# Gated cross-attention block, one core: logits alternate with the values' product in four parts, GpSimd scales half of the rows, and slot and fill run in another order

## The chip, the core and the metric

The kernel runs on one core of a Trainium2 chip. The metric is device time in microseconds (us) for one launch that computes all 64 batches. TensorE is called PE, its weight loads PEld, VectorE DVE, ScalarE ACT, GpSimd POOL; SP issues most of the DMAs. The kernel before took 286.74 us in the median of three runs (286.05 to 289.85).

## The reference

For each of 64 batches, x is 256 x 256 (positions by features), ctx is 77 x 256, and everything is float32:

```python
def _L0_xattn_ref(query, memories, mask, W, b):
    q = jnp.einsum('bsd,od->bso', query, W) + b
    add_mask = (1.0 - mask.astype(q.dtype)) * NEG
    attn_logits = jnp.einsum('bqd,bkd->bqk', q, memories) + add_mask
    attn_weights = jax.nn.softmax(attn_logits, axis=-1)
    return jnp.einsum('bqk,bkd->bqd', attn_weights, memories)
def _L0_ffn_ref(x, weight):
    return jnp.einsum('bsi,oi->bso', x, jnp.sign(weight))
x = x + jnp.tanh(g_xattn[0]) * _L0_xattn_ref(_layernorm(x), ctx_1024, mask, W, b)
x = x + jnp.tanh(g_ffn[0]) * _L0_ffn_ref(_layernorm(x), L0_ffn_weight)
```

## The kernel before

One batch's 256 rows lie on 128 partitions, two rows each (T = 2). W is folded into the keys: `m_sb` is W times the keys of a pair of batches, so the logits are one product of the normalised, transposed x with `m_sb`.

The engines run hand-written streams that meet only at semaphores. Each stream is a pipeline of slots, one for each batch t: eight slots written out, a loop over the middle 48 with eight slots in its body, and eleven written out at the end. Nothing reorders the work: within an engine it runs in the order of the code. In slot t:

- SP moves the scaled rows of batch t+2 from `xs` to `xs_r` by DMA (L282; a copy that gives them the type that PE transposes faster; batches 4 to 59), then issues the load of x of batch t+5 (L245), in even slots the loads of ctx, mask and the four `ctx_sq` pieces (keys of a pair in blocks of 32) for batches t+4 and t+5 (L256, L250, L274), and last the store of batch t-3 (L303).
- POOL makes 1/sqrt(variance) of the first norm of batch t+3 by a power (L324 adds epsilon, L329 the power), and its shift (L338, L340), adds the second half of the rows of the result of batch t-3 (L367), makes the same power and `c2` for the second norm of batch t-2 (L378), and the mask term of batch t+1 (L332).
- ACT copies `p_t` (transposed probabilities of t-1, L448), scales the second half of the feed-forward result of t-3 (L455), copies `x1_hi` of t-2 (L462), makes the exponentials of t (L467), copies `m_sb` (L406) and `x_t` of t+1 (L431), and scales both halves of the rows of t+3 into `xs` (L393).
- DVE makes the statistics of x1 of t-2 (L493), the reciprocal of the sums of t-1 (L558), the first half of the result of t-3 (L566), `c1` (L577), mask and row maximum of the logits of t (L580), `x1_lo` of t-2 (L588), `x1` of t-1 (L596), the statistics of x of t+4 (L493), and in odd slots the 32 x 32 transposes of the keys of a pair (L611).
- PE transposes the probabilities of t-1 (L693), alternates the four logits matmuls of t (L710) with the four transposes of x1 of t-2 (L716), multiplies the probabilities of t-1 with the values (L729), makes half of `m_sb` (L633), transposes x of t+1 (L669; L672 where the rows weren't moved), and runs the feed-forward product of t-2 with the high and the low part of x1 (L747).

A float32 matmul with float32 operands is issued as two passes, so the trace counts it twice; a transpose is one. Before the first slot, PE runs transposes of the identity as a warm-up, DVE centres the query weights, and after slot 0 it prepares the signs of the feed-forward weights (`sign_weights`), all of it in one piece.

## Time and profile before

| | |
|---|---|
| three runs, us | 286.74 (median), 286.05, 289.85 |
| the profiled execution's own time, us | 289.21 |
| its span in the profile, us | 287.4 |
| PE busy | 275.1 us, 96% |
| PEld busy | 263.6 us, 92% |
| DVE busy | 248.2 us, 86% |
| ACT busy | 244.6 us, 85% |
| POOL busy | 214.3 us, 75% |
| DMA | 63.83 MB, mean 222 GB/s |
| mean granted clock of PE | 0.988 |

Busy times overlap between engines, and an instruction's record begins before the end of the one ahead of it on the same engine, so what an instruction costs its engine is the difference between its start and the next one's. Matmuls last longer in the record than they hold PE. The 1.8 us between span and own time lie outside of what the profile shows.

### The profile page before, as it was taken

To read this page: it belongs to the slowest core of one execution; us is meant where nothing else is said; L and a number is where in the kernel's file an instruction comes from. 1 tells how busy PE (TensorE), PEld (TensorE's weight loads), DVE (VectorE), ACT (ScalarE), POOL (GpSimd) and SP (SyncE) were. 2 spreads that over 40 slices of the span, in tenths; PEclk is the share of its full clock that TensorE was granted. 3 is DMA by queue.
4 is the path that set the end of the run, shared out by engine and by line. 5 is a ranking of instruction groups with operands and counts; after the bars stand their busy time and mean duration, and the time that the engine had idled before them with its cause. 6 is when DMAs were issued, how large, how long until landed. Compare 5 with 4: busy or idle time off the path is not lost.

```text
span 287.4 us, 9372 instructions
## 1 busy us (share of the span) xinstructions
PE 275.1 (96%) x2222; PEld 263.6 (92%) x2222; DVE 248.2 (86%) x815; ACT 244.6 (85%) x709; POOL 214.3 (75%) x585
## 2 busy tenths in 40 slices
PE   7789999999999999999999999999999999999982
PEld 6678999999999999999999999999999999999961
DVE  3386999899899999999999999999999999998882
ACT  1568999989899999999999999999999999998742
POOL 2445788878788887888888888888888878886543
PEclk9979999999999999999999999999999999999997
DMA  5815777688977887787788778788878888851212
GB/s 186 250 48 145 238 256 242 190 258 250 291 243 255 252 255 253 233 267 246 247 260 259 251 243 270 233 261 239 264 255 243 263 253 246 265 181 73 76 65 81
DMA packets 61762, 63.83 MB, mean 222 GB/s; under 512 B 24688, under 2 KB 38064, under 8 KB 61744
## 3 DMA queue, kind: packets, MB, share of 16 engines
q1 hardware_dynamic: 60896, 63.10, 70.4%
q10 hardware_dynamic: 848, 0.53, 0.6%
q8 instruction: 7, 0.11, 0.2%
q14 instruction: 11, 0.09, 0.1%
HBM read 32.15 MB, written 16.78 MB: 170 GB/s over the span
## 4 chain that ended last, share of the span: by engine, by line
PE 80%; DMA 5%; SPq 3%; ACT 3%; issue 3%; DVE 3%; POOL 2%; POOLq 0%; DVEq 0%; ACTq 0%
PE ffn_ps L747 20%; PE pv_ps L729 17%; PE l_ps L710 14%; PE ctx_ps L633 10%; PE x1t_ps L716 8%; PE xt_ps L669 5%; PE pt_ps L693 4%; DMA x_in<-in_x_dram 3%; DMA ctx_sq<-in_ctx_dram 2%; ACT xs L393 2%; SPq L274 1%; PE xt_ps L672 1%; DVE x_lo L588 1%; POOL rstd L329 1%; DVE st L493 1%
## 5 line engine op out<-in xcount | busy, mean ns | idle before, releaser
L329 POOL TENSOR_TENSOR rstd<-ve,minus_half 128x2 f32<-128x2 f32 x128 | 88.9, 695 | 10.0
L710 PE MATMUL l_ps<-m_sb,x_t 128*128 128x77 f32 x512 | 77.7, 255 | 0.8 <-ACT m_sb L406 0.5
L710 PEld LDWEIGHTS l_ps<-m_sb,x_t 128*128 128x128 f32 x512 | 74.6, 191 | 1.5 <-ACT x_t L431 0.8
L716 PE MATMUL x1t_ps<-ident,x 128*128 128x128 f32 x256 | 68.8, 273 | 0.0
L393 ACT ACTIVATE xs<-x_in,shift,rstd 128x256 f32<-128x256 f32 x126 | 68.1, 590 | 0.1
L729 PE MATMUL pv_ps<-ctx_v,p_t 77*128 77x256 f32 x256 | 67.0, 384 | 1.0 <-ACT p_t L448 1.0
L747 PE MATMUL ffn_ps<-wf_t,x_hi 128*128 128x256 f32 x256 | 55.6, 299 | 3.3 <-DVE x_lo L588 3.2
L596 DVE SCALAR_TENSOR_TENSOR x<-pv_ps,c,x_in 128x256 f32<-128x256 f32 x128 | 55.5, 475 | 0.7 <-PE pv_ps L729 0.7
L588 DVE TENSOR_TENSOR x_lo<-x1t_ps,x_hi 128x512 fp32r<-128x512 f32 x64 | 44.2, 691 | 13.7 <-ACT x_hi L462 10.8
L367 POOL TENSOR_TENSOR y<-ffn_scaled,x 128x256 f32<-128x256 f32 x64 | 46.5, 726 | 9.5 <-ACT ffn_scaled L455 9.3
L493 DVE BATCH_NORM_STATS2 st<-x_in 128x6 f32<-128x512 f32 x64 | 45.1, 705 | 7.5 <-DMA x_in<-in_x_dram 7.4
L747 PE MATMUL ffn_ps<-wf_t,x_lo 128*128 128x256 f32 x256 | 50.8, 280 | 0.0
L729 PEld LDWEIGHTS pv_ps<-ctx_v,p_t 77*128 77x128 f32 x256 | 43.9, 191 | 5.2 <-ACT p_t L448 1.6
L462 ACT ACTIVATE x_hi<-x1t_ps 128x512 fp32r<-128x512 f32 x64 | 38.2, 597 | 12.0 <-PE x1t_ps L716 11.8
L467 ACT ACTIVATE prob<-neg_l,neg_max 128x77 f32<-128x77 f32 x128 | 44.5, 351 | 3.6 <-DVE neg_max L580 3.6
L716 PEld LDWEIGHTS x1t_ps<-ident,x 128*128 128x128 f32 x256 | 47.2, 185 | 0.0
L633 PEld LDWEIGHTS ctx_ps<-ctx_t,wq_c 128*128 128x128 f32 x256 | 41.5, 192 | 5.3 <-issue 1.3
L633 PE MATMUL ctx_ps<-ctx_t,wq_c 128*128 128x154 f32 x256 | 44.9, 297 | 1.3 <-ACT ctx_t L400 1.3
L493 DVE BATCH_NORM_STATS2 st<-x 128x6 f32<-128x512 f32 x64 | 43.5, 680 | 0.2
L747 PEld LDWEIGHTS ffn_ps<-wf_t,x_hi 128*128 128x128 f32 x256 | 38.6, 188 | 4.8 <-DVE x_lo L588 4.8
L324 POOL TENSOR_TENSOR ve<-st,eps 128x2 f32<-128x2 f32 x128 | 24.9, 195 | 24.2 <-DVE st L493 23.2
L431 ACT ACTIVATE x_t<-xt_ps 128x512 f32<-128x512 f32 x64 | 38.2, 597 | 1.0 <-PE xt_ps L672 0.5
(53 smaller groups left out, 427.4 us busy)
## 6 DMA issues: line engine op xcount, KB each, us to landing
x_in<-in_x_dram SPq DMA_DIRECT2D x64, 256.0 KB, 2.9
out_dram<-y SPq DMA_DIRECT2D x64, 256.0 KB, 2.5
xs_r<-xs SPq DMA_DIRECT2D x56, 256.0 KB, 2.3
ctx_v<-in_ctx_dram SPq DMA_DIRECT2D x32, 154.0 KB
mask_in<-in_mask_BxSxS_ik_dram SPq DMA_DIRECT2D x32, 154.0 KB, 3.4
ctx_sq<-in_ctx_dram SPq DMA_DIRECT2D x116, 40.0 KB, 2.2
wq_raw<-in_L_xattn_W_dram ACTq DMA_DIRECT2D x1, 256.0 KB, 4.0
wf_raw<-in_L_ffn_weight_dram ACTq DMA_DIRECT2D x1, 256.0 KB, 5.1
```

The lines of the kernel that those rows point to most:

```text
L329: pool.tensor_tensor(res[:, i], ve[:, i], minus_half[:], ALU.pow).then_inc(res_done, 1)
L367: pool.tensor_tensor(y[:, i, T - 1], ffn_scaled[:, (r - 3) % 2], x1[:, i, T - 1], ALU.add).then_inc(y_last_done, 1)
L393: act.activation(xs[:, n % R, j], x_in[:, n % N, j], ACT.Identity, scale=rstd1[:, n % R, j:j + 1], bias=shift1[:, n % R, j:j + 1]).then_in ...
L467: ins = act.activation(prob[:, r % 2, j], neg_l[:, r % 2, j], ACT.Exp, scale=-1.0, bias=neg_max[:, r % R, j:j + 1], accum_out=prob_sum[:, ...
L493: dve.bn_stats(st[:, k].rearrange("p j s -> p (j s)"), src[:, i].rearrange("p j d -> p d j")).then_inc(done, 1)
L588: dve.tensor_tensor(x1_lo[:, r % 2], x1t_ps[:], x1_hi[:, r % 2].bitcast(F32), ALU.subtract).then_inc(lo_done, 1)
L596: ins = dve.scalar_tensor_tensor(out=x1[:, i, j], in0=pv_ps[:, j], scalar=c1[:, i, j:j + 1], in1=x_in[:, (r - 1) % N, j], op0=ALU.mult, op ...
L633: ins = pe.matmul(ctx_ps[:, 0:2 * K], wq_c[:, o, c * P:(c + 1) * P], ctx_t[:, pair, o, 0:2 * K], start=(o == 0), stop=(o == C - 1))
L710: ins = pe.matmul(l_ps[:, j * K:(j + 1) * K], x_t[:, r % 2, c, j * P:(j + 1) * P], m_sb[:, c, r % R], start=(c == 0), stop=(c == C - 1))
L716: ins = pe.transpose(x1t_ps[:, c, j * P:(j + 1) * P], x1[:, (r - 2) % R, j, c * P:(c + 1) * P], ident[:])
L729: ins = pe.matmul(pv_ps[:, j], p_t[:, (r - 1) % 2, j * P:(j + 1) * P], ctx_v[:, i], start=True, stop=True)
L747: ins = pe.matmul(ffn_ps[j][:, 0:D], part[:, r % 2, c, j * P:(j + 1) * P], wf_t[:, c], start=(n == 0 and c == 0), stop=(n == 1 and c == C ...
```

## The change

- PE: in slot t the four logits matmuls of batch t alternate with the product of probabilities and values of batch t-1, which is now four matmuls of 128 columns instead of two of 256. The transposes of x of t+1 come next and then `m_sb`. The feed-forward product of t-2 is split: its high part runs ahead of the transposes of the probabilities, now those of batch t itself, and of x1, now of batch t-1; its low part ends the slot.
- ACT: exponentials, `x_t`, `p_t`, `m_sb`, `x1_hi`, `ffn_scaled`, in this order, each as early in the slot as PE's new order makes its input. It scales only the first half of the rows. The attention gate is applied as the scale of the copy of `p_t`, so `c1` is gone from DVE.
- POOL: one addition and one power of 2 x 2 columns serve both norms; it scales the second half of the rows (`scale_last`) at the end of its slot.
- DVE: result of t-3, `x1_lo`, transposes of keys, reciprocal, logits, then x1 of t-1 and at once its statistics, for which it waits for its own x1, then the statistics of x.
- SP: the move into `xs_r` stands behind the loads, and waits for both halves.
- Fill: logits of batches 0 and 1 are both made in slot 0, batches 0 and 1 are transposed in halves that ACT and DVE copy, the exponential's table is loaded first, ACT adds up half of the query weights, feed-forward weights are loaded later and their signs made in two pieces in slot 1, x of batch 2 is loaded ahead of the first mask, and the 32 x 32 route for the keys begins with batch 6 instead of 4.

```diff
+            def scale_last(n):
...
+                j = T - 1
+                pool.tensor_scalar(xs[:, n % R, j], x_in[:, n % N, j], rstd[:, norm1_at(n), 0, j:j + 1],
+                                   shift1[:, n % R, j:j + 1], ALU.mult, ALU.add).then_inc(xs1_done, 1)
...
+                if kinds.start < kinds.stop:
+                    power(r % R, kinds, t + 4)
+                    pool.wait_ge(rstd_done, t + 4)
...
+                    dve.wait_ge(x1_done, t)
+                    at_least(dve, ve_done, t + 1)
+                    moments(x1, i, norm2_at(r - 1), 1, stats2_done)
...
                 for j in range(T):
                     for c in range(C):
-                        if exists(t0, r - 2):
-                            ins = pe.transpose(x1t_ps[:, c, j * P:(j + 1) * P],
-                                               x1[:, (r - 2) % R, j, c * P:(c + 1) * P], ident[:])
+                        if exists(t0, r - 1):
+                            ins = pe.matmul(pv_ps[:, j, c * P:(c + 1) * P], p_t[:, (r - 1) % 2, j * P:(j + 1) * P],
+                                            ctx_v[:, i, c * P:(c + 1) * P], start=True, stop=True)
...
+                if exists(t0, r):
+                    pe.wait_ge(exp_done, t + 1)
+                    at_least(pe, pt_done, t)
+                    for j in range(T):
+                        ins = pe.transpose(pt_ps[0:K, j * P:(j + 1) * P], prob[:, r % 2, j], ident[:])
```

How the instructions stand on three engines, in a slot in the middle of the program. PE before, from the last logits matmul of a slot to the transposes of the probabilities (`pt_ps`) ahead of the next:

```order
L710 MATMUL l_ps<-m_sb,x_t 128x77
L716 MATMUL x1t_ps<-ident,x 128x128
L726 REGISTER_ALU
L729 MATMUL pv_ps<-ctx_v,p_t 128x256 x2
L192 REGISTER_ALU
L633 MATMUL ctx_ps<-ctx_t,wq_c 128x154 x2
L669 MATMUL xt_ps<-ident_r,xs_r 128x128 x4
L747 MATMUL ffn_ps<-wf_t,x_hi 128x256 x2
L747 MATMUL ffn_ps<-wf_t,x_lo 128x256 x2
L747 MATMUL ffn_ps<-wf_t,x_hi 128x256 x2
L747 MATMUL ffn_ps<-wf_t,x_lo 128x256 x2
L693 MATMUL pt_ps<-ident,prob 77x128 x2
```

PE after, from the last logits matmul of a slot to the first of the next:

```order
L707 MATMUL l_ps<-m_sb,x_t 128x77
L712 MATMUL pv_ps<-ctx_v,p_t 128x128
L656 MATMUL xt_ps<-ident_r,xs_r 128x128 x4
L171 REGISTER_ALU
L629 MATMUL ctx_ps<-ctx_t,wq_c 128x154 x2
L741 MATMUL ffn_ps<-wf_t,x_hi 128x256 x4
L747 MATMUL pt_ps<-ident,prob 77x128 x2
L754 MATMUL x1t_ps<-ident,x 128x128 x4
L768 MATMUL ffn_ps<-wf_t,x_lo 128x256 x4
L707 MATMUL l_ps<-m_sb,x_t 128x77
L712 MATMUL pv_ps<-ctx_v,p_t 128x128
```

The transposes of the probabilities moved from the following slot into the one that makes the logits; between the two stand only the transposes of x, `m_sb` and the high part of the feed-forward product.

SP before, in an even slot, from the move on:

```order
L281 REGISTER_ALU
L282 DMA xs_r<-xs 128x512
L245 ISA
L245 DMA x_in<-in_x_dram 128x512
L256 ISA
L256 DMA ctx_v<-in_ctx_dram 77x2x256
L250 DMA mask_in<-in_mask_BxSxS_ik_dram 128x2x154
L274 ISA
L274 DMA ctx_sq<-in_ctx_dram 32x5x64
L274 ISA
L274 DMA ctx_sq<-in_ctx_dram 32x5x64
```

SP after, in an even slot, from the mask to the store:

```order
L228 DMA mask_in<-in_mask_BxSxS_ik_dram 128x2x154
L240 ISA
L240 DMA ctx_sq<-in_ctx_dram 32x5x64
L240 ISA
L240 DMA ctx_sq<-in_ctx_dram 32x5x64
L240 ISA
L240 DMA ctx_sq<-in_ctx_dram 32x5x64
L240 ISA
L240 DMA ctx_sq<-in_ctx_dram 32x5x64
L249 DMA xs_r<-xs 128x512
L280 ISA
L280 DMA out_dram<-y 128x512
```

The move went from the head of the slot to behind seven loads; the store still ends the slot.

DVE before, from `c1` of a slot to the result in the next (`st` are statistics, of x1 where the input is `x`):

```order
L577 TENSOR_TENSOR c<-recip,gate_attn 128x2 [waits exp_done,recip_done,negmask_done,l_psum]
L580 ISA neg_l,neg_max<-l_ps,neg_mask 128x77
L580 ISA neg_max 128x1
L580 ISA neg_l,neg_max<-l_ps,neg_mask 128x77
L580 ISA neg_max 128x1
L588 TENSOR_TENSOR x_lo<-x1t_ps,x_hi 128x512 [waits hi_done]
L596 SCALAR_TENSOR_TENSOR x<-pv_ps,c,x_in 128x256 [waits y_last_done,c1_done,pv_psum]
L596 SCALAR_TENSOR_TENSOR x<-pv_ps,c,x_in 128x256
L493 BN_STATS st<-x_in 128x6 [waits mr1_done,x_loaded2]
L493 BN_STATS st<-x 128x6 [waits ve2_done,x1_done]
L558 RECIPROCAL recip<-prob_sum 128x2 [waits exp_done]
L566 SCALAR_TENSOR_TENSOR y<-ffn_ps,c,x 128x256 [waits y_stored0,c2_done,ffn_psum]
```

DVE after, from the statistics that end a slot through the following odd slot:

```order
L480 BN_STATS st<-x 128x6 [waits ve_done,x1_done]
L480 BN_STATS st<-x_in 128x6 [waits mr1_done,x_loaded2]
L553 SCALAR_TENSOR_TENSOR y<-ffn_ps,c,x 128x256 [waits y_stored0,c2_done,ffn_psum]
L559 TENSOR_TENSOR x_lo<-x1t_ps,x_hi 128x512 [waits hi_done]
L565 STREAM_TRANSPOSE ctx_t<-ctx_sq 128x5x2x32 [waits m_psum,sq_loaded1]
L572 RECIPROCAL recip<-prob_sum 128x2 [waits exp_done,negmask_done,l_psum]
L575 ISA neg_l,neg_max<-l_ps,neg_mask 128x77
L575 ISA neg_max 128x1
L575 ISA neg_l,neg_max<-l_ps,neg_mask 128x77
L575 ISA neg_max 128x1
L592 SCALAR_TENSOR_TENSOR x<-pv_ps,recip,x_in 128x256 [waits y_last_done,recip_done,pv_psum]
L592 SCALAR_TENSOR_TENSOR x<-pv_ps,recip,x_in 128x256
```

The logits now follow the result, `x1_lo` and, in odd slots, the transposes of keys; both statistics end the slot.

## Rows read from the trace of the kernel before

**Rows 1.** Busy time by engine in a stretch: us, then each engine, clock, DMA, GB/s

```profile
100.00:160.00 60.00, 60.00 (x506) 58.45 (x504) 55.66 (x185) 55.80 (x161) 48.84 (x134) 1.00 0.81 251
```

**Rows 2.** Timeline of PE through one slot: start, length, engine, line, operation

```profile
154.31 0.34 PE L710 MATMUL l_ps<-m_sb,x_t 128*128 128x77 f32 x2
...
155.47 1.03 PE L729 MATMUL pv_ps<-ctx_v,p_t 77*128 77x256 f32 x4
156.34 0.69 PE L633 MATMUL ctx_ps<-ctx_t,wq_c 128*128 128x154 f32 x4
...
157.16 0.47 PE L747 MATMUL ffn_ps<-wf_t,x_hi 128*128 128x256 f32 x2
...
158.17 0.38 PE L693 MATMUL pt_ps<-ident,prob 128*77 128x128 f32 x2
```

**Rows 3.** Timeline of PE and POOL at the end of the program

```profile
273.03 0.34 PE L710 MATMUL l_ps<-m_sb,x_t 128*128 128x77 f32 x2
...
277.03 0.60 PE L716 MATMUL x1t_ps<-ident,x 128*128 128x128 f32 x4
...
284.13 0.72 POOL L367 TENSOR_TENSOR y<-ffn_scaled,x 128x256 f32<-128x256 f32 x1 [1.13 <-ACT ffn_scaled L455]
```

**Rows 4.** Timeline of DVE through one slot

```profile
154.24 0.50 DVE L611 STREAM_TRANSPOSE ctx_t<-ctx_sq 128x320 f32<-128x320 f32 x1
154.66 0.67 DVE L493 BATCH_NORM_STATS2 st<-x 128x6 f32<-128x512 f32 x1
...
155.31 0.47 DVE L566 SCALAR_TENSOR_TENSOR y<-ffn_ps,c,x 128x256 f32<-128x256 f32 x1
...
155.76 0.24 DVE L580 CUSTOM_DVE_ANT_0 neg_l<-l_ps,neg_mask 128x77 f32<-128x77 f32 x1
...
156.30 0.69 DVE L588 TENSOR_TENSOR x_lo<-x1t_ps,x_hi 128x512 fp32r<-128x512 f32 x1
156.91 0.87 DVE L596 SCALAR_TENSOR_TENSOR x<-pv_ps,c,x_in 128x256 f32<-128x256 f32 x2
```

**Rows 5.** Timeline of ACT: the exponentials of one slot

```profile
156.20 0.36 ACT L467 ACTIVATE prob<-neg_l,neg_max 128x77 f32<-128x77 f32 x1
...
156.81 0.19 ACT L467 ACTIVATION_READ_ACCUMULATOR prob<-neg_l,neg_max 128x1 f32 x1
```

**Rows 6.** Timeline of POOL: the first norm and the result

```profile
154.69 0.69 POOL L329 TENSOR_TENSOR rstd<-ve,minus_half 128x2 f32<-128x2 f32 x1
155.46 0.19 POOL L338 TENSOR_TENSOR mr<-st,rstd 128x2 f32<-128x2 f32 x1
...
155.88 0.73 POOL L367 TENSOR_TENSOR y<-ffn_scaled,x 128x256 f32<-128x256 f32 x1
```

**Rows 7.** Timeline of SP's queue: DMA issues of an even slot

```profile
155.59 0.44 SPq L245 DMA_DIRECT2D x_in<-in_x_dram  x1
...
157.26 1.85 SPq L274 DMA_DIRECT2D ctx_sq<-in_ctx_dram  x4
159.34 0.37 SPq L303 DMA_DIRECT2D out_dram<-y  x1
```

**Rows 8.** L282, issue to landing: all from 60 to 250 us

```profile
DMA to landing us min/median/max: 2.3/2.3/6.0
```

**Rows 9.** L282, issue to landing: the issue at 159.84 us alone

```profile
DMA to landing us min/median/max: 2.8/2.8/2.8
```

**Rows 10.** Timeline of DVE and PE in the fill

```profile
14.65 0.70 DVE L493 BATCH_NORM_STATS2 st<-x_in 128x6 f32<-128x512 f32 x1 [1.05 <-DMA x_in<-in_x_dram]
...
16.44 0.69 DVE L536 TENSOR_REDUCE row_sum<-wf_sign 128x2 f32<-128x512 f32 x1
...
18.14 0.16 DVE L558 RECIPROCAL recip<-prob_sum 128x2 f32<-128x2 f32 x1
...
22.07 0.45 PE L710 MATMUL l_ps<-m_sb,x_t 128*128 128x77 f32 x2
```

## What the change was predicted to do

> **What bounds the kernel now.** I read the busy times by stretch first. In 60 us from the middle of the loop PE is busy for all 60, PEld for 58.45, at full clock, while DVE and ACT have 4 us to spare and POOL 11 [rows 1]. So PE sets the loop, and what other engines do counts only where it makes PE wait. The timeline of PE says what a batch costs: its slot begins with the first logits matmul at 154.31 and, as two transposes of 0.22 follow 158.17, the next begins at 158.39, 4.08 us later, with no wait in between [rows 2]. In pieces, start to start: four groups of a logits matmul and an x1 transpose 1.16, the product with the values 0.87 (four passes), `m_sb` and the transposes of x 0.82, the feed-forward product 1.01, the transposes of the probabilities 0.22. A transpose of 128 columns costs 0.11, also where four stand in a row with a weight load each: (0.60 - 0.27) / 3, 0.27 being the length of one [rows 3]. So a logits matmul (two passes) costs 0.29 - 0.11 = 0.18. Sixty-four batches by 4.07 make 260 us; of the span of 287.4 some 27 are fill and drain. In the fill PE waits: the third slot begins only at 22.07 [rows 10]. In the drain 11.8 us pass from the logits of batch 63 at 273.03 to the end of the last result at 284.85 [rows 3].
>
> **PE's own work.** It hardly changes. The product with the values becomes eight passes of 128 columns instead of four of 256: 8 x 0.11 = 0.87 as before, if the four further weight loads hide behind passes of 0.11, as those of the transposes do [rows 3]. The slot is then: logits and values 4 x (0.18 + 0.22) = 1.59, transposes of x and `m_sb` 0.82, high part 0.51, probabilities 0.22, x1 0.44, low part 0.50, together 4.08. I take no gain and no loss.
>
> Of these loads the Trainium skill, TensorE: Matmul & The Clock Gate, section LDWEIGHTS, gives columns / 1.2 ns for a load, 107 ns for 128 columns, whatever the rows. That is as much as a pass of 128 columns takes here, so by it nothing is to spare for a load that starts late; a load in the open would add four times 0.107 us to a batch. The rows of transposes agree with hidden loads.
>
> **The new chain inside a slot.** Formerly the probabilities were transposed a slot later; now PE reaches them 1.59 + 0.82 + 0.51 = 2.92 us after the slot's start, and behind them wait its x1 transposes, the low part and the next slot. The chain: the last logits matmul begins at 3 x 0.40 = 1.19 and ends 0.34 later [rows 2], 1.53. With a lag of 0.04 between engines (an estimate, small beside the rest) and 0.06 for the reciprocal, DVE starts at 1.63; from its first logits instruction to ACT's first exponential pass 0.44 [rows 4, 5]; the exponentials take 156.81 + 0.19 - 156.20 = 0.80 [rows 5]; so they end at 2.87, and PE can go on at 2.92. That is a tie: no loss by this sum, and each 0.1 us that it is wrong costs 0.1 a batch. In odd slots DVE must first finish the result (its matmuls end some 0.2 into the slot; 0.38 long, an estimate from its 0.47 and the 0.08 by which DVE's next one starts early), `x1_lo` (0.61, start to start) and the transposes of keys (0.42, [rows 4]): 1.61 instead of 1.57, 0.04 late. With the tie as its only cover I take 0.03 in each of 28 odd slots, 0.8 us.
>
> Later in the slot DVE makes x1 (0.87), waits for it (I take 0.08, as POOL waits for itself between 155.38 and 155.46, [rows 6]), and makes the statistics of 0.59 and 0.71: done at 2.03 + 0.87 + 0.08 + 0.59 + 0.71 = 4.28, when the next slot's result can start at 4.29. It fits; `c1`, 0.07, is gone. ACT loses one half of the rows, 0.49 of some 3.5 us. It wasn't the bound, so this is worth nothing.
>
> **POOL and SP.** POOL starts 0.28 into the slot, when both statistics are there. Addition (0.20) and mask run to 0.65, the power to 1.34 if four columns cost what two do, 0.69 [rows 6], and to 1.84 if cost goes with columns (0.69 less the 0.19 of a plain instruction is 0.50 for two). Two waits and three small instructions more, y starts at 2.1 (2.6) and ends at 2.83 (3.33). Scaling half the rows follows, at most the 0.73 of the two-input y [rows 6], and ends at 3.5 (4.0), ahead of the next start at 4.36. It hides.
>
> Here is the narrow place. SP now waits for y at the end of each slot before it issues the next slot's loads. From an odd slot: store at 2.87, x at +0.57, the `ctx_sq` issues 1.67 later, the move 2.08 after these (157.26 to 159.34) [rows 7]: 7.19 us after the start of the odd slot. The move lands 2.3 later in the median [rows 8], 2.8 for an issue that stands behind `ctx_sq` [rows 9]: 9.5 to 10.0. PE wants it at two slots and 1.59: 9.74. Before, a move was issued ahead of the loads of its slot. At 2.3 nothing is lost. I take no loss as likeliest, since POOL's power is a fixed cost as far as the rows show one size only, but the other side stands as a rival.
>
> **Fill and drain.** Before, DVE held back the logits of batch 1 until all sign work was done, at 18.14. Statistics of x of batch 4, bound by their DMA, still come first (14.65, next start 15.26). Then logits 0.40, signs (16.44 - 15.27 = 1.17), x1 and its statistics 0.87 + 0.08 + 0.59, centring 18.14 - 16.44 = 1.70, four transposes with lag 0.5: 20.6 for the third slot, where it was 22.07 [rows 10]. That is 1.5 less; I take 1.7 with the earlier start of batch 0, and bound it by 0.5 (DMAs as slow, the keys of batch 4 by way of PE) and 4. Drain: from the logits of 63 I count a slot of 4.1; values product 1.0 (to 5.1); x1 0.9, its transposes 0.6 (6.7), `x1_hi` 0.6 (7.4); high part, `x1_lo` meanwhile to 8.3, low part 0.6, scaling 0.5, y 0.7: 10.2 instead of 11.8 [rows 3]. That is 1.6 less.
>
> **The sum.** Against the profiled execution, 289.21: + 0.8 - 1.7 - 1.6 = 286.7 us. It lies 2.47 above the median of the three runs; carried over to it, 286.74 - 2.5 = 284.2.
>
> **Rivals.**
> - The move is late. With a doubled power and 2.8 to landing it comes at 10.5, 0.75 late; with one of the two 0.25 late. A stall in one pair gives the next pair that time back, so a pair costs half: 28 pairs by 0.12 to 0.38 are 3.4 to 10.6 us, 287.6 to 294.8. For it: only one size of the power is in the rows, and the issue behind `ctx_sq` did take 2.8. Against: the median of 2.3.
> - The chain from logits to probabilities ends slower than before: one mechanism, at one place, the wait ahead of the transposes of the probabilities. If the chain is 0.2 us longer than my sum (lags of 0.1 instead of 0.04 at three crossings), 60 slots lose 12 us: 296.2. It makes the kernel slower by 2% from 0.14 a batch on. For it: the margin is nil. Against: every term but the lags stands in a row.
> - The weight loads of the split product are not hidden: 4 x 0.11 x 64 = 28 us, 312. The row of four transposes with loads speaks against it.
> - The fill gives more: logits of 0 and 1 in slot 0, with earlier loads, save the 4 us of my bound instead of 1.7, and the drain 2.5 instead of 1.6: 281.0, as DVE's waits for DMA there would allow.
>
> **How the numbers follow.** Forecast 0.42 (own range 282.5 to 286.5), late move 0.26 (from no change to 2.8% slower), slow chain 0.09, weight loads 0.02, better fill 0.17, and 0.04 that the fill gains nothing and all else cancels, same as before. A measurement here tells 2% from no change, 281.0 and 292.5. Faster by more: half of the better fill and a little of the forecast beyond its own range, 0.15. Slower by more: the chain, the loads and the worst of the late move, 0.15. The rest, 0.70. The range reaches from 279.5 to 291.5.
>
> **What would show it.** Between slots of the loop 4.08 us and PE busy for 60 of 60. If the move is late: waits of PE's transposes of x for the DMA `xs_r`, in odd slots alone, and a power of over 1 us in POOL's rows. If the chain is: waits of `pt_ps` for ACT. The eight passes of `pv_ps` 0.11 apart. Third slot near 20.5; last result 10.2 after the last logits. The forecast is wrong if a slot takes over 4.15, or under 4.05, which no term of mine explains.

## The result and the profile after

The changed kernel takes 310.75 us in the median (308.43 to 313.33, ten runs), the kernel before 287.03 (ten runs): a ratio of 1.081, 95% interval 1.076 to 1.086. It is 23.7 us slower; forecast were 284.2 and at most 291.5. The profiled executions took 308.4 and 289.21 us, with spans of 306.3 and 287.4: 308.4 is the changed kernel's fastest, 289.21 lies 2.2 above the other kernel's median, so the two traces show 18.9 of the 23.7 us.

Busy times and a stretch from the middle of the loop, after (page, and the row that answers to [rows 1], with the same columns):

```profile
PE 293.9 (96%) x2482; PEld 285.1 (93%) x2482; DVE 252.0 (82%) x752; ACT 212.4 (69%) x649; POOL 218.7 (71%) x529
...
100.00:160.00 60.00, 59.97 (x516) 58.62 (x515) 52.25 (x154) 44.68 (x136) 45.53 (x109) 1.00 0.71 226
```

PE is as full as before, at full clock; all other engines have more to spare. So the slots grew by what PE itself does. One slot of PE, after (timeline, start and length; it answers to [rows 2]):

```profile
127.82 0.42 PE L707 MATMUL l_ps<-m_sb,x_t 128*128 128x77 f32 x2
128.07 0.43 PE L712 MATMUL pv_ps<-ctx_v,p_t 77*128 77x128 f32 x2
128.34 0.34 PE L707 MATMUL l_ps<-m_sb,x_t 128*128 128x77 f32 x2
128.52 0.43 PE L712 MATMUL pv_ps<-ctx_v,p_t 77*128 77x128 f32 x2
128.78 0.34 PE L707 MATMUL l_ps<-m_sb,x_t 128*128 128x77 f32 x2
...
129.23 0.34 PE L707 MATMUL l_ps<-m_sb,x_t 128*128 128x77 f32 x2
...
129.59 0.54 PE L656 MATMUL xt_ps<-ident_r,xs_r 128*128 128x128 f32 x4
129.97 0.76 PE L629 MATMUL ctx_ps<-ctx_t,wq_c 128*128 128x154 f32 x4
130.46 0.74 PE L741 MATMUL ffn_ps<-wf_t,x_hi 128*128 128x256 f32 x4
131.04 0.38 PE L747 MATMUL pt_ps<-ident,prob 128*77 128x128 f32 x2
131.25 0.60 PE L754 MATMUL x1t_ps<-ident,x 128*128 128x128 f32 x4
131.61 0.72 PE L768 MATMUL ffn_ps<-wf_t,x_lo 128*128 128x256 f32 x4
132.17 0.38 PE L707 MATMUL l_ps<-m_sb,x_t 128*128 128x77 f32 x2
```

The slot lasts 132.17 - 127.82 = 4.35 us with no wait marked in it. A group of a logits matmul and a part of the values' product takes 128.78 - 128.34 = 0.44 (0.447 in the mean of the loop), where I had 0.18 + 0.22 = 0.40. The weight loads tell why. PEld in the same slot of after, then in a slot of before (timeline, x2 is a pair):

```profile
127.79 0.30 PEld L707 LDWEIGHTS l_ps<-m_sb,x_t 128*128 128x128 f32 x2
128.00 0.30 PEld L712 LDWEIGHTS pv_ps<-ctx_v,p_t 77*128 77x128 f32 x2
128.23 0.30 PEld L707 LDWEIGHTS l_ps<-m_sb,x_t 128*128 128x128 f32 x2
128.45 0.30 PEld L712 LDWEIGHTS pv_ps<-ctx_v,p_t 77*128 77x128 f32 x2
...
129.57 0.42 PEld L656 LDWEIGHTS xt_ps<-ident_r,xs_r 128*128 128x128 f32 x4
```

```profile
150.14 0.30 PEld L710 LDWEIGHTS l_ps<-m_sb,x_t 128*128 128x128 f32 x2
150.32 0.19 PEld L716 LDWEIGHTS x1t_ps<-ident,x 128*128 128x128 f32 x1
150.43 0.30 PEld L710 LDWEIGHTS l_ps<-m_sb,x_t 128*128 128x128 f32 x2
150.61 0.19 PEld L716 LDWEIGHTS x1t_ps<-ident,x 128*128 128x128 f32 x1
```

After, a load starts every 0.11 us, without a break: 16 loads from 127.79 to 129.57 are 1.78 us, whatever pass belongs to them. Before, a group has three loads in 0.29: the second load of the logits 0.11 after the first, the transpose's 0.18 - 0.11 = 0.07 after that, the next 0.11 later. The Trainium skill, TensorE: Matmul & The Clock Gate, section LDWEIGHTS, gives columns / 1.2 ns for a load. For 128 columns that makes 107 ns and for 16 loads an estimate of 1.71 us; the trace agrees, with 1.78, or 0.111 each.

The time over the whole program, from the starts of slots (first logits matmul): the fourth slot starts at 24.84 instead of 26.92 (-2.1); the 60 slots to that of batch 63 at 292.61 take 267.8 instead of 246.1 (+21.7, 4.46 a slot instead of 4.10); from there to the end 13.7 instead of 14.4 (-0.7). Sum +18.9, the difference of the spans. (The 2.1 are not a gain of the change; the part on the fill below says why.) Undisturbed slots last 4.35 instead of 4.07, 60 x 0.28 = 17 us; the other 5 us are gaps: slots alternate between 4.35 and 4.43, and three in eight take about 4.5. Who waits between 100 and 250 us, after (waits: us in total, times, longest):

```profile
ACT prob L430 <- DVE neg_max L575: 37.1, 34, 1.3
...
DVE recip L572 <- PE l_ps L707: 11.4, 21, 0.6
```

VectorE waits for PE's logits and ScalarE for the row maxima that VectorE makes of them; nobody waits for `xs_r`. POOL's power, after, and its new scaling (one line's instructions, min/median/max in ns):

```profile
L302 POOL TENSOR_TENSOR rstd<-ve,minus_half x69: 692/1017/1019, 5.9 to 300.3; 128x4 f32<-128x4 f32 x59, 128x2 f32<-128x2 f32 x10
```

```profile
L318 POOL TENSOR_SCALAR xs<-x_in,rstd,shift x34: 550/556/567, 100.2 to 246.2; 128x256 f32<-128x256 f32 x34
```

### The profile page after: what moved, and what is told of

The parts are those of the page before. It is cut to its first block and busy times, and to the rows that moved or that the text cites. A ratio compares the mean times of both kernels' runs of the same rounds, so it can differ in the third digit from the quotient of the medians.

```text
span 306.3 us, 9774 instructions
## 1 busy us (share of the span) xinstructions
PE 293.9 (96%) x2482; PEld 285.1 (93%) x2482; DVE 252.0 (82%) x752; ACT 212.4 (69%) x649; POOL 218.7 (71%) x529
## 5 line engine op out<-in xcount | busy, mean ns | idle before, releaser
L712 PE MATMUL pv_ps<-ctx_v,p_t 77*128 77x128 f32 x512 | 108.6, 296 | 0.2 <-ACT p_t L449 0.2
L707 PE MATMUL l_ps<-m_sb,x_t 128*128 128x77 f32 x504 | 90.1, 261 | 0.5 <-DVE x_t L504 0.3
L712 PEld LDWEIGHTS pv_ps<-ctx_v,p_t 77*128 77x128 f32 x512 | 77.2, 191 | 0.4 <-ACT p_t L449 0.4
L302 POOL TENSOR_TENSOR rstd<-ve,minus_half 128x4 f32<-128x4 f32 (+1 forms) x69 | 67.2, 974 | 5.5
L368 POOL TENSOR_TENSOR y<-ffn_scaled,x 128x256 f32<-128x256 f32 x64 | 47.1, 735 | 13.7 <-POOL shift L309 9.4
L592 DVE SCALAR_TENSOR_TENSOR x<-pv_ps,recip,x_in 128x256 f32<-128x256 f32 x128 | 55.8, 478 | 0.2
L298 POOL TENSOR_TENSOR ve<-st,eps 128x4 f32<-128x4 f32 (+1 forms) x69 | 13.8, 200 | 48.4 <-DVE st L480 48.4
L741 PE MATMUL ffn_ps<-wf_t,x_hi 128*128 128x256 f32 x256 | 47.2, 306 | 0.7 <-ACT ffn_scaled L468 0.7
L553 DVE SCALAR_TENSOR_TENSOR y<-ffn_ps,c,x 128x256 f32<-128x256 f32 x64 | 31.0, 484 | 17.3 <-PE ffn_ps L768 13.1
L754 PE MATMUL x1t_ps<-ident,x 128*128 128x128 f32 x256 | 38.5, 273 | 0.8 <-DVE x L592 0.8
L384 ACT ACTIVATE xs<-x_in,shift,rstd 128x256 f32<-128x256 f32 x62 | 37.3, 601 | 1.0 <-POOL shift L309 1.0
```

The lines of the kernel that those rows point to most:

```text
L302: pool.tensor_tensor(rstd[:, i, kinds], ve[:, i, kinds], minus_half[:, kinds], ALU.pow).then_inc(rstd_done, 1)
L368: pool.tensor_tensor(y[:, i, T - 1], ffn_scaled[:, (r - 3) % 2], x1[:, i, T - 1], ALU.add).then_inc(y_last_done, 1)
L592: ins = dve.scalar_tensor_tensor(out=x1[:, i, j], in0=pv_ps[:, j], scalar=recip[:, i, j:j + 1], in1=x_in[:, (r - 1) % N, j], op0=ALU.mult, ...
L707: ins = pe.matmul(l_ps[:, j * K:(j + 1) * K], x_t[:, r % 2, c, j * P:(j + 1) * P], m_sb[:, c, r % R], start=(c == 0), stop=(c == C - 1))
L712: ins = pe.matmul(pv_ps[:, j, c * P:(c + 1) * P], p_t[:, (r - 1) % 2, j * P:(j + 1) * P], ctx_v[:, i, c * P:(c + 1) * P], start=True, stop ...
L741: pe.matmul(ffn_ps[j][:, 0:D], x1_hi[:, r % 2, c, j * P:(j + 1) * P], wf_t[:, c], start=(c == 0), stop=False)
```

## The experiments

Theory A: the loads. A load of 128 columns for a float32 matmul takes PE 0.11 us unless a pass as long covers it; the transposes of x1 that used to alternate with the logits gave such cover and asked little themselves. Rival B: the new order of the probabilities and its chain. Rival C: the late move, GpSimd, SP. In each series the kernel before ran on the same chip; its medians were 287.0, 287.5, 289.0, 286.6 and 286.3 us.

### Parts of the change in the kernel before

**Split alone** (`b_pv4`).

```diff
-                        ins = pe.matmul(pv_ps[:, j], p_t[:, (r - 1) % 2, j * P:(j + 1) * P], ctx_v[:, i],
-                                        start=True, stop=True)
+                        for c in range(C):
+                            ins = pe.matmul(pv_ps[:, j, c * P:(c + 1) * P], p_t[:, (r - 1) % 2, j * P:(j + 1) * P],
+                                            ctx_v[:, i, c * P:(c + 1) * P], start=True, stop=True)
```

> The kernel before, with the values' product split into four matmuls of 128 columns in its old place, in a row, not alternating. Theory A: eight passes with eight loads, each 0.11, 0.88 instead of 0.87: no change, within 1 us of 287. A narrower rival A2 (the split itself costs: loads stand in the open as soon as passes are 128 columns wide): four more loads of 0.11 in the open, +0.44 a slot, +28 us, 315. B and C: no change.

287.83 us, ratio 1.003 (1.001 to 1.005): the split costs next to nothing while the four parts stand in a row (slots of 4.08 to 4.10); its eight passes are 0.112 apart. This half of my prediction held.

**Logits in a row** (`b_noalt`): the x1 transposes stand behind the four logits matmuls.

> The kernel before, with its four logits matmuls in a row and its four x1 transposes in a row behind them. Theory A: logits 8 loads x 0.11 = 0.88 and transposes 0.44, 1.32 instead of 1.16: +0.16 in each of 62 slots, +10 us, about 297; logits passes 0.11 apart. My prediction's own pricing of a logits matmul at 0.18 would give 4 x 0.18 + 0.44 = 1.16, no change. B and C: no change, 287.

293.52 us, ratio 1.024 (1.022 to 1.025), slots of 4.185: +0.115 where A gave 0.16 and my pricing of a logits matmul 0. Its weight loads in one slot:

```profile
151.53 0.97 PEld L710 LDWEIGHTS l_ps<-m_sb,x_t 128*128 128x128 f32 x8
152.37 0.47 PEld L718 LDWEIGHTS x1t_ps<-ident,x 128*128 128x128 f32 x4
152.81 0.73 PEld L730 LDWEIGHTS pv_ps<-ctx_v,p_t 77*128 77x128 f32 x4
```

Eight loads take 0.84 and four of transposes 0.44, together 1.28 instead of 1.16. A logits matmul in a row costs 0.21, not 0.18. The direction is A's, the size two thirds of what it gave, since the first of the transposes' loads again follows after 0.07.

**Alternation with the split product** (`b_lpv4`): x1 transposes in a row, then logits and four parts of the values' product.

> The kernel before, with one part of the change alone: its four x1 transposes stand in a row ahead of the logits, and the logits alternate with the values' product in four parts of 128 columns. Theory A (every 128-column weight load of a float32 matmul takes PE 0.11 us, whether a pass covers it or not; only a transpose's load is cheaper): logits and values 16 loads x 0.112 = 1.79 to 1.86, x1 transposes 0.44, together 2.27 instead of 2.03, so +0.24 to 0.27 in each of 62 slots: +15 to +17 us, about 303, and passes of logits and values 0.11 apart. Rival B (the slowdown comes from the new order of the probabilities and the chain behind them): this kernel keeps the old order of the probabilities, so it stays within 2 us of the kernel before, 287. Rival C (late move, GpSimd): 287 as well.

365.76 us, ratio 1.276, which none of the theories gave. The groups are 0.447 us apart as in the changed kernel, which is A's part. The rest I had not seen: the slots last 5.22 to 5.38, since the logits now wait for `p_t`, and ScalarE makes `p_t` only behind exponentials, `m_sb`, `x_t` and the rows, which themselves hang on those logits. A closed ring of 5.3 us; the total tells nothing on A against B, the groups do.

### Parts taken back or halved in the changed kernel

**Whole product behind the logits** (`a_pv256`), the alternation undone:

```diff
-                        if exists(t0, r - 1):
-                            ins = pe.matmul(pv_ps[:, j, c * P:(c + 1) * P], p_t[:, (r - 1) % 2, j * P:(j + 1) * P],
-                                            ctx_v[:, i, c * P:(c + 1) * P], start=True, stop=True)
...
+                if exists(t0, r - 1):
+                    for j in range(T):
+                        ins = pe.matmul(pv_ps[:, j], p_t[:, (r - 1) % 2, j * P:(j + 1) * P], ctx_v[:, i],
+                                        start=True, stop=True)
...
```

> The changed kernel with the values' product again as two matmuls of 256 columns, behind the four logits matmuls. Theory A: logits 0.88, values 0.87, 1.75 instead of 1.85: natural slot 4.25, and since the last logits matmul starts 0.7 us earlier in its slot, the waits of the probabilities' transposes for the exponentials go (4 to 6 us in all); a remaining wait for the copy of m_sb in every other slot. Sum -6 to -12 us from 310: 298 to 304. Rival B (the chain alone): periods of 4.35 stay, only the waits go: 304 to 306. Prediction's pricing: 4.08 a slot, 292.

306.91 us, ratio 1.069 (1.065 to 1.073): outside A's 298 to 304, nearer to B's range. Undisturbed slots go from 4.35 to 4.32 only: eight loads of the logits (0.90) and four passes of 0.216 are 1.76 instead of 16 loads at 0.111, 1.78. I had set the changed kernel's group at 1.85 and so expected 0.10. Whom the logits alternate with now is gone either way; that it is no longer the transposes stays.

**Half the moving columns** (`a_pvhalf`), half of the values' product left out in the loop:

```diff
-                            ins = pe.matmul(pv_ps[:, j, c * P:(c + 1) * P], p_t[:, (r - 1) % 2, j * P:(j + 1) * P],
-                                            ctx_v[:, i, c * P:(c + 1) * P], start=True, stop=True)
+                            w = P if isinstance(t, int) else P // 2
+                            ins = pe.matmul(pv_ps[:, j, c * P:c * P + w], p_t[:, (r - 1) % 2, j * P:(j + 1) * P],
+                                            ctx_v[:, i, c * P:c * P + w], start=True, stop=True)
```

> The changed kernel; in the 48 slots of the loop each matmul of the values' product moves only 64 of its 128 columns (half of that product is left out there). The weights loaded are the same. Theory A (loads bind in the alternating group): no change, 0 to -2 us from 310. Rival P (the passes bind: 8 passes of 0.107 halved): -0.43 a slot, -20 us, 290.

309.71 us, ratio 1.071 (1.059 to 1.083): no change, and slots of 4.34 and 4.42 for 4.35 and 4.43. Its groups of PE (timeline):

```profile
151.48 0.38 PE L707 MATMUL l_ps<-m_sb,x_t 128*128 128x77 f32 x2
151.70 0.38 PE L713 MATMUL pv_ps<-ctx_v,p_t 77*128 77x64 f32 x2
151.91 0.40 PE L707 MATMUL l_ps<-m_sb,x_t 128*128 128x77 f32 x2
152.14 0.38 PE L713 MATMUL pv_ps<-ctx_v,p_t 77*128 77x64 f32 x2
152.36 0.40 PE L707 MATMUL l_ps<-m_sb,x_t 128*128 128x77 f32 x2
```

With half of the columns to move, a group still takes 152.36 - 151.91 = 0.45. So the columns that move through PE don't bind there. This run alone leaves two readings: the loads bind, or each pass has a fixed cost of 0.11 whatever it loads. The next run tells them apart.

**Half the loaded columns** (`a_lhalf`), logits of half the rows left out in the loop: each logits matmul loads 64 columns of `x_t`.

> The changed kernel; in the 48 slots of the loop each logits matmul loads only 64 of the 128 columns of x_t as weights (half of the rows get no logits there). Same passes of 77 columns. Theory A (loads bind): loads of 0.055 hide, a group goes from 0.446 to about 0.39 (0.065 + 0.11 + 0.11 + 0.107): -0.22 a slot, -10 us, 300. Rival P (passes bind) or a fixed cost for each load: no change, 310.

349.8 us, ratio 1.216: a miss, and the contrary of what I expected.

```profile
153.33 0.35 PE L708 MATMUL l_ps<-m_sb,x_t 128*64 128x77 f32 x2
153.61 0.49 PE L713 MATMUL pv_ps<-ctx_v,p_t 77*128 77x128 f32 x2
154.03 0.35 PE L708 MATMUL l_ps<-m_sb,x_t 128*64 128x77 f32 x2
```

A group takes 0.70 instead of 0.45: weights of 64 columns between weights of 128 cost PE more than the smaller load could save, so the total tells nothing on A. The loads inside a group do (timeline of PEld):

```profile
153.33 0.19 PEld L708 LDWEIGHTS l_ps<-m_sb,x_t 128*64 128x64 f32 x2
153.61 0.30 PEld L713 LDWEIGHTS pv_ps<-ctx_v,p_t 77*128 77x128 f32 x2
```

One load of 64 columns is recorded with 0.134 us and the pair with 0.19, so the second starts 0.055 after the first; one of 128 columns is recorded with 0.19 and the pair with 0.30, 0.11 apart. The distance halves with the loaded columns (0.055 in all 115 pairs from 100 to 250 us). Together with the run before, in which half of the moving columns left it at 0.11, this shows that the loads set the pace, and speaks against a fixed cost of each pass. The loss comes where the width changes: there a load starts only together with its own pass (153.33 and 153.33, 153.61 and 153.61), where in the changed kernel it starts 0.11 ahead of it (128.23 and 128.34). Why it does was not tested.

**The move ahead of the loads** (`a_movefirst`), `if moves(t0, r + 2): move_xs(t0, r + 2)` at the head of SP's slot again.

> The changed kernel with SP's move into xs_r ahead of the slot's loads, as before. Theory A and B: no change, within 1.5 us of 310. Rival C (the late move costs): several us faster, up to 10.

360.28 us (353.4 to 362.5 in four executions). No theory had that. SP's queue, from a result's store to the next move (timeline), and the wait that follows:

```profile
147.22 0.36 SPq L280 DMA_DIRECT2D out_dram<-y  x1
150.72 0.47 SPq L249 DMA_DIRECT2D xs_r<-xs  x1
151.39 0.44 SPq L224 DMA_DIRECT2D x_in<-in_x_dram  x1
```

```profile
DVE ctx_t L565 <- DMA ctx_sq<-in_ctx_dram: 18.5, 11, 1.9
```

SP stands for some 3.1 us at the move, from 147.58 to 150.72, as its rows are ready only in the slot itself, with the loads behind it. `ctx_sq` comes late, VectorE's key transposes with it, and the logits stand behind these. So the move's place behind the loads is needed here.

**Logits alternating with the transposes of x** (`a_xtalt_mf`), with the move ahead of the loads.

> The changed kernel in another order on PE: the logits of t alternate with the four transposes of x of t+1, the values' product follows as two matmuls of 256 columns, the rest of the slot as it is; the move into xs_r goes ahead of the loads again, since its rows are wanted 1.6 us earlier. Theory A (a logits load costs 0.11 wherever it stands, a transpose of 0.11 covers one of them): logits and transposes as before 1.16, values 0.87, the rest as in the changed kernel 2.05 (m_sb 0.38, high part 0.51, probabilities 0.22, x1 0.44, low part 0.50): 4.08 a slot, and the probabilities' chain has 0.3 us more room. From 310: -0.27 x 60 = -16 and 4 us of waits, about 290; with the changed kernel's faster fill it may come to 285, below the kernel before. Rival B (the new order of the probabilities itself costs): periods of 4.3 or more stay, over 300.

357.13 us, spoiled by the same move. Its undisturbed slots last 4.29, not 4.08: a group of logits and a transpose of x takes 0.31 instead of 0.29, 0.07 for all four; the values' product behind them takes 0.93 instead of 0.87, and the rest of the slot 2.13 where I had taken 2.05. A transpose of x, at 0.09 in a row, is a shorter cover than one of x1 at 0.11; that this is why a group grew is argued, not shown. A as I had put it was too simple.

**GpSimd relieved** (`a_actscale`): ScalarE scales both halves.

> The changed kernel with both halves of the rows scaled on ScalarE again, as before, none on GpSimd in the loop. Theory A: GpSimd's share is hidden, no change: within 2 us of 310, or a little slower since ScalarE takes 0.49 more a slot ahead of the exponentials. Rival C (GpSimd's scaling delays something): 3 us or more faster.

310.23 us, ratio 1.072 (1.063 to 1.081): no change.

**`m_sb` ahead of `p_t`** (`a_msb`) on ScalarE.

> The changed kernel with one edit on ScalarE: m_sb is copied ahead of p_t instead of behind it. Theory: the gap ahead of the first logits load in even slots (0.285 in the profile) is the wait for m_sb; 0.1 to 0.25 of it goes in each of 30 slots: -3 to -7 us, 304 to 307. If the gap is PE's own handling of the waits at the slot's head: no change, 310.

311.23 us: no change, slots still 4.35 and 4.44. In this order PE wants both copies at the head of the slot, `p_t` for the first part of the values' product, so the gap only changes its cause.

### The partner given back

**Logits alternate with x1 transposes of t-2 again** (`a_x1talt`), values' product whole behind them, all else as changed; **the same with `m_sb` ahead of `p_t`** (`a_x1talt_m`).

```diff
-                        if exists(t0, r - 1):
-                            ins = pe.matmul(pv_ps[:, j, c * P:(c + 1) * P], ...)
+                        if exists(t0, r - 2):
+                            ins = pe.transpose(x1t_ps[:, c, j * P:(j + 1) * P],
+                                               x1[:, (r - 2) % R, j, c * P:(c + 1) * P], ident[:])
```

ScalarE copies `x1_hi` ahead of the exponentials, VectorE makes `x1_lo` behind the logits.

> The changed kernel, everything kept (GpSimd's scaling, late move, fill, probabilities transposed in their own slot, feed-forward product in two parts) but the partner of the logits: they alternate with the transposes of x1 again, of batch t-2, and the values' product follows as two matmuls of 256 columns. Theory A (next load 0.112 for a matmul, 0.068 for a float32 transpose; a step costs the longer of its pass and the next load): group of logits and transpose 0.29 as before, slot near 4.07 by its work, plus the short gap that the changed kernel has at the head of its slots (0.05 and 0.28 in turn): 4.1 to 4.25, that is -0.2 to -0.35 on 60 slots from 310.5: 289 to 298, and 285 to 287 if the gap goes too. Rival B (the order of the probabilities and its waits are the cause): no group helps, over 300. Rival C (GpSimd's scaling or the late move): still there, over 300.

> As the kernel before it in this list (logits alternate with transposes of x1 in the changed kernel), and ScalarE copies m_sb ahead of p_t. If the gap of 0.28 at the head of every other slot is the wait for m_sb, the slots go to 4.07 to 4.12 and the kernel to 283 to 287, with the changed kernel's fill and the old loop: at or below the kernel before. If the gap isn't m_sb, the same time as without this edit.

312.84 and 303.34 us, ratios 1.083 and 1.049, both misses: over 300, as rivals B and C had it. The slots say more than the total. The shortest are 4.15 in the first and 4.07 in the second, the 4.07 of the kernel before: A, and `m_sb` now matters, since `p_t` is wanted 1.2 us later. But many slots are longer, in the middle of the loop up to 5.6. Waits of the second from 60 to 250 us (its profiled execution, 308.45 us, is the longest of the four):

```profile
PEld xt_ps L656 <- DMA xs_r<-xs: 14.2, 12, 2.3
...
DVE ctx_t L561 <- DMA ctx_sq<-in_ctx_dram: 13.3, 12, 2.1
PE xt_ps L656 <- DMA xs_r<-xs: 9.8, 10, 1.9
```

This is my late move. The changed kernel hides it behind its longer slots; at 4.07 us it shows.

**SP mended.** The move between mask and `ctx_sq` (`a_x1talt_mm`); that and the store of a result one slot later, so that SP doesn't wait for it ahead of the loads (`a_best`); the same two edits in the changed kernel as it stands (`a_sp`):

```diff
-                if exists(t0, r - 3):
-                    i = (r - 3) % R
-                    sp.wait_ge(y_done, t - 2)
-                    sp.wait_ge(y_last_done, t - 2)
+                if exists(t0, r - 4):
+                    i = (r - 4) % R
+                    sp.wait_ge(y_done, t - 3)
+                    sp.wait_ge(y_last_done, t - 3)
```

> The same kernel with only the move between the mask and ctx_sq, and the store in its old place at the slot's end. The move is then issued 2 us earlier in even slots and ctx_sq 0.5 later. Expected: waits for xs_r go (about 17 us in 37 slots), those for ctx_sq stay or grow, 290 to 300. If the wait for the result isn't the cause but the order behind it, this alone brings 285.

> As the kernel with logits alternating with x1 transposes and m_sb ahead of p_t (303.34, undisturbed slots of 4.07 but longer ones with waits for the DMAs xs_r and ctx_sq), and two edits on SP: the store of a result is issued one slot later, so that SP no longer waits for the result ahead of the loads, and in even slots the move stands between the mask and ctx_sq. If SP's wait for the result makes the DMAs late: the waits for xs_r and ctx_sq go (35 us in 37 slots of the trace), slots 4.07 to 4.1 throughout, 282 to 286, at or below the kernel before (287). If the landings themselves are too slow at this pace: waits stay, 295 or more.

> The changed kernel itself with the same two edits on SP (later store, move ahead of ctx_sq), PE's order untouched. Theory A: at 4.35 to 4.5 us a slot the DMAs are in time anyway, so no change, 308 to 311. Rival C (the late move is a cause of the changed kernel's loss as it stands): 3 us or more faster.

314.10, 292.24 (ratio 1.018, 1.015 to 1.021) and 310.77 us. The first two lie above what I expected of them, by 14 and by 6 us. Moving the move alone trades the waits for `xs_r` for more on `ctx_sq` (22.7 us in 190). With the later store most of both go, and from batch 20 on nearly all slots take 4.07 to 4.18. In the changed kernel itself the same edits do nothing: rival C costs it nothing.

**The clock in the fill.** `a_best` still lost time in its fill. PE's row of busy times from 18 to 28 us, first the changed kernel, then `a_best`:

```profile
18.00:28.00 10.00, 8.71 (x74) 8.47 (x75) 7.40 (x27) 6.14 (x21) 6.80 (x17) 1.00 0.26 81
```

```profile
18.00:28.00 10.00, 9.40 (x42) 8.79 (x43) 4.62 (x15) 4.21 (x12) 4.96 (x12) 0.50 0.26 71
```

The granted clock is 0.50, the 1.2 GHz of its two levels, and PE gets through 42 instructions instead of 74. The slot of batch 2 takes 28.06 - 19.51 = 8.5 us; in the changed kernel it took 24.84 - 19.23 = 5.6. Ahead of it PE had stood:

```profile
16.81 0.44 PE L760 MATMUL pt_ps<-ident,prob 128*77 128x128 f32 x2 [0.84 <-ACT prob L439]
18.60 1.12 PE L766 MATMUL ffn_ps<-ident,wf_c 128*128 128x128 f32 x4 [1.35 <-DVE wf_c L542]
```

Two kernels fill these gaps with 20 transposes of the identity, `warm_up(8)` and `warm_up(12)` in slot 1: `a_best_warm`, and `a_ls_warm`, in which the move also stands behind `ctx_sq` as in the changed kernel.

> The kernel of 292.24 us (logits alternate with x1 transposes, m_sb ahead of p_t, later store, move ahead of ctx_sq) with 20 transposes of the identity more in slot 1, where PE stands idle for 2 us ahead of the probabilities of batch 1 and the feed-forward weights. In its profile the granted clock is 0.50 from 18 to 28 us, behind that idle time. If the idle time is what lowers the clock: clock 1.0 in that stretch, the fourth slot's start 3 to 3.5 us earlier, 289 to 290 in the median. If the clock falls anyway: no change, 292.

> As the one before it in this list, but the move stays behind ctx_sq. ctx_sq is then issued 1.2 us earlier in even slots and the move 2 us later, which with the later store should still land ahead of PE's transposes. If DVE's remaining waits for ctx_sq (6.4 us in the trace, and slots of 5.92 and 4.72 early in the program) come from the move ahead of it: 286 to 288, at the kernel before; if the landings are slow: as the other, 289 to 290.

288.87 us, and 284.97: a ratio of 0.995 (0.993 to 0.997), half a per cent faster than the kernel before. Of the 24 executions of these two kernels 23 have a mean granted clock of 0.995 or more; all six of `a_best` have 0.993 or less. The fill and the loop of `a_ls_warm`:

```profile
18.00:28.00 10.00, 9.85 (x81) 8.88 (x79) 7.78 (x26) 7.50 (x24) 6.63 (x18) 1.00 0.19 57
100.00:160.00 60.00, 60.00 (x501) 57.70 (x499) 55.93 (x172) 50.99 (x149) 49.53 (x119) 1.00 0.80 251
```

The clock stays at 1.00, the slots of batches 3 to 58 take 4.07 to 4.10 each, and from 60 to 250 us neither `xs_r` nor `ctx_sq` is waited for. That the move had to stay behind `ctx_sq` I had right this time: 3.9 us between the two kernels, and 284.97 is below the 286 to 288 that I expected. In `a_best_warm` the fourth slot starts at 25.97 instead of 28.06, 2.1 us earlier where I expected 3 to 3.5.

This kernel also settles rival B. It still transposes the probabilities in their own slot, scales on GpSimd, and moves the rows behind the loads, and its slots last 4.07. `m_sb` first and the later store, which it has besides, change nothing in the changed kernel (`a_msb`, `a_sp`), and the whole product brings 3.8 us there (`a_pv256`). What it gives back is the partner of the logits.

## Why the prediction was wrong

- **"A logits matmul costs 0.29 - 0.11 = 0.18."** This is the step that failed. The group of 0.29 is no sum of two prices: it holds two loads 0.11 apart and a third only 0.07 behind, and the transpose's pass covers the load that follows. Next to the split product there is no such cover, and the group costs four loads, 0.447. Four groups: 1.78 instead of 1.59, which is 0.19 of the 0.28 by which an undisturbed slot grew.
- **"If the four further weight loads hide behind passes of 0.11, as those of the transposes do."** For the split itself this is right (`b_pv4`). But the product's whole passes of 0.216 had room for a load of 0.11, and its parts have none. I gave the loads a rival with 0.02 and a price of 28 us, as four extra loads in the open. The mechanism was close to this one, the price differed: no load stands in the open, all 16 come one behind the other. That its 312 lies near the measured 310.75 is luck: the groups account for 60 x 0.19 = 11 us, and the rest is made up of the other parts of the slot and of gaps, which that rival did not have. The row of transposes that I held against it says nothing on loads behind a pass of 77 columns.
- **The rest of the slot** was a little short. In the slot shown above it goes from 129.59 to 132.17, 2.58 us, where I had 2.49, and these 0.09 are the other third of the growth, 5 us in 60 slots; no run took them apart: transposes of x and `m_sb` 0.87 (0.82 forecast), high part 0.58 (0.51), probabilities and x1 0.57 (0.66), low part 0.56 (0.50).
- **The chain inside a slot**: forecast a tie, 0.8 us in all. The last logits matmul starts at 129.23, 1.4 into its slot instead of 1.19, and everything behind it, PE's own work too, is later by as much. The tie held: ahead of the transposes of the probabilities the 60 slots lose under 1 us. The 60 slots exceed 4.35 each by 6.8 us in all, and 4.6 of these stand between the low part and the next slot's first logits matmul: 0.67 in every other slot for 0.56 in the shortest. That gap was not forecast, PE wanting `p_t` and `m_sb` at the slot's head. That it goes with `m_sb` first once `p_t` is wanted later is shown (4.56 to 4.07 between `a_x1talt` and `a_x1talt_m`); what each of the other long slots waits for, three in eight, was not taken apart.
- **POOL and SP**: the power of four columns takes 1.02, between my bounds of 0.69 and 1.19; the scaling 0.56, under 0.73. The late move had 0.26 and cost nothing here, but only since slots of 4.35 leave it time. At the 4.07 that I forecast it would have cost. 303.34 against 284.97 is more than the 3.4 to 10.6 us that I gave it, but that pair also has the store's place, `ctx_sq`, the fill's clock and 2.7 us between the two series in it, so the price of the move alone is not shown. I had let the move alone be late; `ctx_sq` in the same queue is late with it.
- **Fill**: forecast was the third slot near 20.5, 1.5 to 1.7 us earlier. It starts at 19.23 instead of 22.07, 2.8 earlier, and the fourth 2.1 earlier. The likeness to 1.7 is luck, for the rows of [rows 10] come from an execution whose granted clock fell in the fill, and I took 22.07 for the price of the work. The stretch from 18 to 20 us (windows), first the kernel before, then `b_pv4`, whose fill differs from it only in the split:

```profile
18.00:20.00 2.00, 2.00 (x7) 1.65 (x7) 1.14 (x11) 0.79 (x4) 0.18 (x1) 0.50 0.00 0
```

```profile
18.00:20.00 2.00, 1.97 (x18) 1.74 (x16) 1.94 (x8) 1.68 (x7) 0.03 (x1) 1.00 0.00 0
```

  In `b_pv4`, at 1.00 throughout, the third slot starts at 19.95 and the fourth at 24.85 (timeline):

```profile
24.85 0.34 PE L710 MATMUL l_ps<-m_sb,x_t 128*128 128x77 f32 x2
```

  So with the clock at 1.00 on both sides the third slot gains 19.95 - 19.23 = 0.7 us and the fourth, at 24.84 for 24.85, nothing: the 1.7 was a gain that the change doesn't make. Of the 2.1 us between 22.07 and 19.95 some 0.5 were there before the clock fell (second slot at 15.88 and 15.40). The clock also explains much of the difference between medians and traces: of the changed kernel's executions those with a mean clock of 0.996 and more took 308.4 to 309.5 us, those with 0.985 to 0.989 from 310.6 on. What such a fill costs is shown by `a_best` and `a_best_warm`, 3.4 us between their medians; I had not thought of it.
- **Drain**: the last logits start at 292.61, the last result ends at 302.98 + 0.72 = 303.70: 11.1 us, 10.2 forecast, 11.8 before [rows 3]: 0.7 gained instead of 1.6.

```profile
292.61 0.39 PE L707 MATMUL l_ps<-m_sb,x_t 128*128 128x77 f32 x2
...
302.98 0.72 POOL L368 TENSOR_TENSOR y<-ffn_scaled,x 128x256 f32<-128x256 f32 x1 [0.97 <-ACT ffn_scaled L468]
```

  The slot of batch 63 took 4.3 and the probabilities' transposes in it waited 0.64 for the exponentials.

What I named as the sign of failure, a slot over 4.15, came.

## What to carry to other kernels

Where PE alternates float32 matmuls of at most 128 columns, price a group by its loads and by who stands next to whom, not by differences of group prices: here each load of 128 columns was 0.11 us and asked for a pass as long ahead of it. Before an interleaving is changed, ask what its old partner covered. And when a kernel is made slower by its bound engine, the transfers behind it look harmless; mend the engine and look again at each queue, and at the clock in the fill. Read the granted clock of a stretch before its rows are used as a price: the third slot of nearly the same fill started at 22.07 after a stretch at 0.50, and at 19.95 at 1.00 throughout.

## What the runs showed of the hardware that I had not expected

- The start of the load for a transpose of x1 follows that of a logits matmul by 0.07 us, that of another matmul by 0.11, though both load 128 columns.
- Half of the moving columns, same time (309.71 for 310.75); half of the loaded columns, 0.70 instead of 0.45 a group, though two such loads start 0.055 apart instead of 0.11.
- After gaps of 0.84 and 1.35 us within 14 to 18.6 us, PE ran at 0.50 until 28 us although it was busy for 9.4 of the 10; with 20 more transposes in the gaps it stayed at 1.00. The changed kernel's own profiled execution, with gaps of 0.80 and 0.95 us, stayed at 1.00; those of `a_msb` and `a_sp`, nearly the same code in the fill, had a longest gap of 1.27 and 1.67 and fell to 0.50. What decides it is open.
